# Earlier weight loads and an earlier second state in a Mamba phase, four more landing tiles in the expert phases around it

### What does this kernel compute?

```python
def _layernorm(x): ...                              # over the last axis, eps 1e-5

def ffn(x):                                         # x (2048, 512), E = 8, K = 2, I = 256
    logits = x @ router_w.T
    scores, top_idx = top_k(logits, 2)
    comb = zeros((T, E)).at[arange(T)[:, None], top_idx].set(scores)
    g, u = einsum('td,edi->eti', x, wg), einsum('td,edi->eti', x, wu)
    moe = einsum('etd,te->td', einsum('eti,eid->etd', silu(g) * u, wd), comb)
    return moe + silu(x @ sg_w + sg_b) * (x @ su_w + su_b) @ sd_w + sd_b

def mamba(h):                                       # NH = 64 heads of P = 64, N = 128, D_INNER = 4096
    z, xBC, dt = split(h @ W_in.T)                  # W_in (8512, 512)
    x, Bm, Cm = split(silu(causal_conv4(xBC) + conv_b))
    dt = softplus(dt + dt_bias)
    A_cum = cumsum(dt * -exp(A_log))                # in chunks of the sequence
    y = (C B^T * exp(A_cum_l - A_cum_s)) @ (x * dt)             # within a chunk
      + exp(A_cum) * C @ previous_state                         # from the chunks before
      + D_param * x
    state = state * exp(A_last) + B^T ((x * dt) * exp(A_last - A_cum))
    g = y * silu(z)
    return (g * rsqrt(mean(g * g) + eps) * norm_w) @ W_out.T

x = hidden                                          # (2, 1024, 512)
x = x + 0.5 * ffn(_layernorm(x))
x = x + mamba(_layernorm(x))
x = x + 0.5 * ffn(_layernorm(x))
```

### What does the change do?

There are three parts. In the middle phase SyncE's loop is turned by some steps: the next weights are loaded one step earlier, ahead of the out weights and of one pair of decays (`load_cum`, `load_rise`), and each round starts there; the order of the other loads stays. VectorE does `combine(1)`, which makes the second state, ahead of `add_carry(0)`, a sum that the state does not need; `combine` gets a wait that keeps its buffer of carries. In the expert phases a fourth group of four landing tiles is placed in the weight ring entry of an expert that is done; VectorE adds the first group one tick earlier, and ScalarE reports "all stored" one tick earlier.

```diff
@@ -192,7 +192,7 @@
     SPARE = TILES - 2 * T
     RIN, ROUT = 4, 3
     AHEAD = 3
-    XS, YS, GROUP, GROUPS = 3, 2, 4, 3
+    XS, YS, GROUP, GROUPS = 3, 2, 4, 4
     BIG = 3.0e38
     ctx = ExitStack()
     with ctx:
@@ -295,7 +295,11 @@
         def landing(n):
 
             i = n % (GROUP * GROUPS)
-            return xn[:, HALF + i, :] if i < HALF else raw_tiles[:, i - HALF, :]
+            if i < HALF:
+                return xn[:, HALF + i, :]
+            if i < HALF + GROUP:
+                return raw_tiles[:, i - HALF, :]
+            return in_hi[:, (E - 2) % RIN, i - HALF - GROUP, :].bitcast(F32)
 
         block = ctx.enter_context(nc.Block())
 
@@ -592,7 +596,7 @@
             round_out(1)
             for g in range(JOBS):
                 tick(g)
-                if g == LAST + 2:
+                if g == LAST + 1:
                     all_stored()
             high_h(JOBS - 1)
 
@@ -820,9 +824,7 @@
             order_pairs()
             for g in range(4, JOBS):
                 tick(g)
-                if g == LAST + 1:
-                    combine(0)
-                if g > LAST:
+                if g >= LAST:
                     combine(g - LAST)
             low_h(JOBS - 1)
             accumulate(JOBS - 2)
@@ -1210,20 +1212,29 @@
                     load_cum(k, 0, 0, j, first=True)
                 for j in range(2):
                     load_rise(k, 0, 0, j, first=True)
-                load_cum(k, 0, 1, 0)
-                with sp.Fori(1, G) as gi:
+
+                def round_of(gi, second=False):
                     load_in(gi + (sx + 1), gi * GC + X0, gi * 4 + (sz + 2), gi * GC + Z0)
+                    if not second:
+                        load_out(gi + (k * G - 1), gi - 1)
+                    load_cum(k, gi, -1, 0)
+                    if not second:
+                        load_rise(k, gi, -2, 1)
                     load_cum(k, gi, -1, 1)
                     load_rise(k, gi, -1, 0)
                     load_cum(k, gi, 0, 0)
                     load_rise(k, gi, -1, 1)
                     load_cum(k, gi, 0, 1)
                     load_rise(k, gi, 0, 0)
-                    load_out(gi + k * G, gi)
-                    load_cum(k, gi, 1, 0)
-                    load_rise(k, gi, 0, 1)
+
+                round_of(1, second=True)
+                with sp.Fori(2, G) as gi:
+                    round_of(gi)
                 if k + 1 < batches:
                     load_in(sx + G + 1, B0, sz + 4 * G + 2, DT0, HEADS)
+                load_out(k * G + G - 1, G - 1)
+                load_cum(k, G - 1, 1, 0)
+                load_rise(k, G - 1, 0, 1)
                 load_cum(k, G - 1, 1, 1)
                 for j in range(2):
                     load_rise(k, G - 1, 1, j)
@@ -1736,6 +1747,8 @@
 
                     n = U * CPB + c
                     cols = slice(c * P, (c + 1) * P)
+                    if c >= 2:
+                        dve.wait_ge(s_sum, n - 1)
                     dve.wait_ge(s_y2, n + 1)
                     if c % 2 == 0:
                         dve.wait_ge(s_rise[c // 2], U * 32 + 32)
@@ -1795,8 +1808,8 @@
                 next_rows(0, 1)
                 conv(0, (1,))
                 next_stats(0)
+                combine(1)
                 add_carry(0)
-                combine(1)
                 conv(0, (2,))
                 conv(0, (3,))
                 add_carry(1)
```

### What does the profiler show before the change?

How to read it: one execution, slowest core, us unless ns; L and a number is a source line. 1 busy time by engine, 2 the same in 40 slices (tenths; PEclk the granted TensorE clock), 3 DMA queues, 4 the chain that set the end, 5 groups by cost and what they waited for, 6 DMA issues and landing times. The chain is left out here.

```text
span 2524.3 us, 44170 instructions
## 1 busy us (share of the span) xinstructions
PE 2286.2 (91%) x11910; PEld 1787.3 (71%) x11910; DVE 1727.5 (68%) x3568; ACT 1431.0 (57%) x2891; POOL 1474.6 (58%) x1306
## 2 busy tenths in 40 slices
PE   5899976999999999999878999999999998579997
PEld 3677754777777777777656777777777776358776
DVE  6422275778787878778867878787878887753225
ACT  5133324677667766677536677667766775423332
POOL 2876241666666666666416666666666665178533
PEclk8999988999999999999889999999999999689999
DMA  8665441333333334333203443443333332166545
GB/s 332 231 191 161 130 131 34 101 88 87 96 101 90 87 89 95 103 87 87 69 13 97 105 87 87 96 104 87 87 96 103 88 87 50 51 225 186 163 149 172
DMA packets 204906, 285.33 MB, mean 113 GB/s; under 512 B 16289, under 2 KB 148459, under 8 KB 204817
## 3 DMA queue, kind: packets, MB, share of 16 engines
q1 hardware_dynamic: 185936, 219.18, 32.2%
q0 software_dynamic: 18880, 65.02, 8.2%
HBM read 225.43 MB, written 58.72 MB: 113 GB/s over the span
## 5 line engine op out<-in xcount | busy, mean ns | idle before, releaser
L1297 POOL TENSOR_TENSOR mamba_mix<-mamba_mix,mamba_scores 128x512 f32<-128x512 f32 x256 | 330.5, 1291 | 279.7 <-ACT mamba_mix L1481 279.7
L1959 PE MATMUL mamba_p_proj<-mamba_xt_lo,mamba_in_hi 128*128 128x512 f32 x1056 | 464.0, 439 | 23.2 <-DVE mamba_bc L1670 15.4
L1960 PE MATMUL mamba_p_proj<-mamba_xt_hi,mamba_in_hi 128*128 128x512 f32 x1056 | 417.1, 395 | 0.0
L1961 PE MATMUL mamba_p_proj<-mamba_xt_hi,mamba_in_lo 128*128 128x512 f32 x1056 | 417.0, 395 | 0.0
L1477 ACT ACTIVATE mamba_mix<-mamba_cum_l,mamba_cum_g 128x128 f32<-128x128 f32 x1024 | 324.5, 390 | 0.3 <-DMA mamba_cum_l<-mamba_cum_rows 0.3
L1665 DVE SCALAR_TENSOR_TENSOR mamba_xs<-mamba_p_proj,mamba_taps,mamba_xs 128x511 f32<-128x511 f32 (+2 forms) x384 | 285.6, 744 | 42.8 <-ACT mamba_xs L1411 33.6
L1291 POOL TENSOR_TENSOR mamba_xend<-mamba_xdt,mamba_to_end_g 128x512 f32<-128x512 f32 x128 | 160.5, 1254 | 218.0 <-DVE mamba_xdt L1723 218.0
L1696 DVE TENSOR_TENSOR mamba_total<-mamba_p_out,mamba_total 128x512 f32<-128x512 f32 x256 | 177.0, 692 | 148.9 <-PE mamba_p_out L1995 144.5
L1959 PEld LDWEIGHTS mamba_p_proj<-mamba_xt_lo,mamba_in_hi 128*128 128x128 f32 x1056 | 201.8, 191 | 77.8 <-DVE mamba_bc L1670 15.9
L654 DVE TENSOR_TENSOR ffn_h<-ffn_p_gu,ffn_sil 128x256 f32<-128x256 f32 x110 | 46.9, 426 | 296.5 <-ACT ffn_sil L539 296.4
L1961 PEld LDWEIGHTS mamba_p_proj<-mamba_xt_hi,mamba_in_lo 128*128 128x128 f32 x1056 | 200.7, 190 | 45.3
(11 more groups left out here) (335 smaller groups left out, 5472.4 us busy)
## 6 DMA issues: line engine op xcount, KB each, us to landing
mamba_cum_l<-mamba_cum_rows SPq DMA_DIRECT2D x128, 512.0 KB, 5.9
mamba_rise<-mamba_exp_rows SPq DMA_DIRECT2D x256, 128.0 KB, 5.5
ffn_xs<-slots_in SPq DMA_DIRECT2D x78, 256.0 KB, 2.7
slots_out<-ffn_y SPq DMA_DIRECT2D x78, 256.0 KB, 2.4
mamba_raw_x<-in_t SPq DMA_DIRECT2D x34, 512.0 KB, 7.4
mamba_raw_z<-in_t SPq DMA_DIRECT2D x32, 512.0 KB, 8.1
mamba_raw_out<-out_t SPq DMA_DIRECT2D x32, 512.0 KB, 3.7
slots_out<-ffn_xs SPq DMA_DIRECT2D x1, 9984.0 KB, 41.9
```

The source lines that it names most:

```text
L1297: pool.tensor_tensor(mix[:, c % 2, :, :], mix[:, c % 2, :, :], scores[:, b * CPB + c, :].unsqueeze(1).broadcast_to([P, GH, P]), ALU.mult). ...
L1959: pe.matmul(bank, in_hi[:, piece, kk, :], xt_lo[:, kk, c], start=(kk == 0), stop=False)
L1960: pe.matmul(bank, in_hi[:, piece, kk, :], xt_hi[:, kk, c], start=False, stop=False)
L1961: last = pe.matmul(bank, in_lo[:, piece, kk, :], xt_hi[:, kk, c], start=False, stop=(kk == KT - 1))
```

### What were the times without the change?

| | before |
|---|---|
| device time, median of 3 (lowest to highest) | 2527.09 us (2515.66 to 2529.03) |
| the profiled execution: time, span | 2526.1 us, 2524.3 us |
| TensorE matmuls busy | 2286.2 us (91%) |
| VectorE busy | 1727.5 us (68%) |
| GpSimd busy | 1474.6 us (58%) |
| ScalarE busy | 1431.0 us (57%) |
| TensorE busy from 440 to 1230 us, first sequence of the middle phase | 757.6 of 790 us, granted clock 0.99 |
| TensorE busy from 1290 to 2085 us, second sequence | 754.6 of 795 us, granted clock 0.98 |
| weights, issue to landing (512 KB each) | 7.4 and 8.1 us |
| loads in one group: decays issued, out weights issued, decays issued, next weights issued | 836.66, 842.61, 849.44, 852.19 us |
| next weights of one group and of the next, issued | 801.33 and 852.19 us |
| decays, issue to landing (512 KB; 2 x 128 KB) | 5.9 us; 5.5 us |

### Faster or slower?

The kernel now needs 1.6% more time.

The changed kernel took 2566.14 us (median of 8; 2564.16 to 2569.08) against 2525.76 us (median of 8; 2515.66 to 2529.03) before, a ratio of 1.0165 with a 95% interval of 1.015 to 1.018: 40 us slower. The profiled execution took 2565.0 us, its span is 2563.3 us.

The account below looks back on a forecast made before the run. The prediction took TensorE to set the pace in nearly all of the middle phase. Gains of 27 + 13 + 9 = 49 us off 2527 gave 2478, set at 2481 us for waits coming back, range 2462 to 2507.

Parts of the forecast that it names:

- TensorE sets the pace in the middle phase, and its waits for scores and state lengthen the run.: Middle phase: TensorE sets the pace; its scan waits, 31.4 us for scores and 23.2 us for state, end last.
- The weights are loaded about 13 us earlier, so ScalarE's wait of 1.25 us goes, and 27 of 31.4 us of TensorE's wait for the scores with it.: Middle phase: next weights issued about 13 us earlier in the 50.9 us group period; 27 us gained.
- The state ahead of the sum takes away the wait of 0.59 us in each group, 13 us in all.: Middle phase: second state before the 1.01 us sum removes TensorE's 0.59 us wait; 13 of 16.5 us taken.
- The end of each expert phase gains 4.5 us, 9 in all.: Expert phases' ends: four more landing tiles let four gathers issue in GpSimd's idle time; 4.5 us twice, 9 us.
- The decays could be held up by the weights among them, and the time be 2582 us.: Middle-phase loads: 3.7 us passed to the exponentials in 28 groups adds 104 us, about 2582 us; slower had chance 0.03.

### Why was the prediction wrong?

The kernel was forecast to go from 2527 to 2481 us and went to 2566 us. The main cause is VectorE's new order. It puts the sum of the carry, which reads two SBUF inputs, behind the second combine, where an instruction of GpSimd has just begun: in one slot of a group the product of the scores, in the other the remainder of the out weights. The sum then lasts until that instruction has ended (1.37 us instead of 0.42, and 1.44 instead of 1.01), the convolution behind it is late, and TensorE waits for the convolution: 82.7 us in all, 4.4 before. The new order alone made the kernel before 46 us slower (2570 us); with the old order put back into the changed kernel it took 2528 us; and with the new order kept but the carry read from PSUM, so that the sum has one SBUF input, it took 2516 us.

Step by step:

- *TensorE sets the pace in the middle phase, and its waits for scores and state lengthen the run.* Right. Its waits in the scan, for scores, state and convolution, rose by 45 us (59.0 to 103.6), and the middle phase with them. What the forecast had at nothing was the third of them, the wait for the convolution.
- *The weights are loaded about 13 us earlier, so ScalarE's wait of 1.25 us goes, and 27 of 31.4 us of TensorE's wait for the scores with it.* The first half is right: in the repeating groups no wait of ScalarE for these weights is left (32.7 us in 26 waits before). The gain was too large and only gross. Of the 28 waits four, at the start of the two sequences, last 3.2 to 3.6 us and make 13.8 of the 31.4 us; the load does not touch them, they are there after (3.2 to 3.7 us), and TensorE's wait fell by 17 us. And GpSimd, which needs the rounded weights, now takes their remainder earlier, over a halo step of VectorE (the convolution's short step on one to three columns); with the load order alone TensorE waits 27.0 us for it in 30 waits, 4.1 us before. With the load order alone the kernel was 8 us slower (ratio 1.0031, interval 1.0019 to 1.0043), not 27 us faster.
- *The state ahead of the sum takes away the wait of 0.59 us in each group, 13 us in all.* The wait did go: from 23.2 us in 57 waits to 6.6 us in 29, a gain of 16.6 us. This is the step that failed, because it ended there. The sum was taken as an instruction of fixed length that can be put anywhere, at no price; the new order alone costs 46 us net. The trace of before had the warning: the row with the sum gives 1.01 us, where 0.42 us is the same sum's time in the group's other slot. The forecast read the 1.01 us as a cost to be moved out of the way and did not ask what made it, a product of GpSimd that ran from 831.71 to 833.01 while the sum stood from 832.28 to 833.29. Where the sum was not held, with the carry in PSUM, the new order was 12 us faster than the old one (2516 and 2528 us), near the 13 forecast; this run freed the sums held before as well, so the nearness may be chance.
- *The end of each expert phase gains 4.5 us, 9 in all.* Right in kind, too large in size: 5.6 us in all by the traces, and 4.7 us between a run with the landing tiles and one without (2528.0 and 2532.7 us, both with the new load order and VectorE's old order). GpSimd's last gather moved 6.3 us ahead in the first expert phase, but the middle phase's first instruction only 3.1 us (355.24 to 352.10). In the last phase the stretch from the pause ahead of the gathers to the end of the span shrank from 79.8 to 77.3 us, 2.5 us: the sixteen gathers left now wait for the stored outputs (GpSimd stands idle for 17.76 us until ScalarE reports them), and VectorE's last instructions follow each other without the wait of 2.62 us for a gather that they had.
- *The decays could be held up by the weights among them, and the time be 2582 us.* It did get slower, but by another mechanism. The decays' transfers took 6.3 us instead of 5.9, and ScalarE waited for them once, for 0.4 us. The load order alone cost 8 us, of which the halo step's waits account for 5.5 (22.9 us more, less the 17.4 gained).

The sum of the measured parts: 46 us of the order, 8 us of the loads and 5.6 us back make 48 us against 40 measured. The parts are not independent, since both move VectorE against GpSimd: with the order alone the kernel took 2570 us, and with the order, the loads and the 5.6 us of the expert phases' ends 2566 us, so next to the new order the loads cost some 1 us, which is within the spread of the runs.

The Trainium skill's page "SBUF — State Buffer", section "Who interferes with whom", states that a VectorE instruction with two SBUF inputs contends with a GpSimd instruction that reads SBUF. It states there too that one with at most one SBUF input does not, as long as it is outside the 2-port performance modes, and in its section "Summary: rules for kernel authors" that the second to issue "fully blocks" until the first is done. The traces agree: 1.37 us under a product of GpSimd with the carry in SBUF, 0.42 us at the same place with the carry in PSUM.

### What carries over to other kernels?

Before moving a VectorE instruction with both inputs in SBUF, look at what GpSimd does in the two places, in the timeline of both engines: here a sum of 0.42 us became one of 1.37 us by standing 0.2 us behind a GpSimd product, and moving one sum in each slot cost 46 us in 2525. A mean in the groups that lies well above the shortest of its kind (514 against 410 ns) is the sign that this goes on already. Where the order has to stay, one input in PSUM frees the instruction: with the carry left in its PSUM bank, the same order was 50 us faster. A wait that is taken away from an engine ahead of GpSimd also moves GpSimd's work, and that can land on VectorE: with the weights loaded earlier, a halo step on three columns went from 428 to 1029 ns on average.

### What did the runs show of the hardware?

A halo step of VectorE, on one to three columns, took 0.20 to 0.21 us with GpSimd idle, and one on two columns 1.14 us when it began 0.15 us into a GpSimd instruction of 1.27 us: what it costs is what is left of GpSimd's instruction and not its own size. In the rows shown, the held halo step on two columns ends 0.02 us after GpSimd's instruction and every held sum 0.28 to 0.29 us after it, where a sum alone takes 0.42 us. From 440 to 1230 us these halo steps made up 33.0 us before, in 96 instructions, and 55.5 us after, in 90. VectorE instructions with an input in PSUM kept their time: 742 and 738 ns on average for the step on 510 columns before and after, 403 to 422 ns for every sum with the carry in PSUM.

Two inputs are not the only case. A copy of 128x32 (`mamba_cum_g`), with its one input in SBUF, lasts 447 ns on average before, where a remainder of GpSimd runs beside it, and 112 ns after, where the shift in time has taken it clear of GpSimd. Before:

```profile
841.17 1.29 POOL L1245 TENSOR_TENSOR mamba_out_lo<-mamba_raw_out,mamba_out_hi 128x512 fp32r<-128x512 f32 x1
842.01 0.48 DVE L1710 COPY mamba_cum_g<-mamba_cum 128x32 f32 x1
```

After, where GpSimd's last instruction ended at 796.77:

```profile
797.00 0.11 DVE L1721 COPY mamba_cum_g<-mamba_cum 128x32 f32 x1
```
